# Edge-attention GNN layer on one core: a sort that ends with sets of 256 instead of full order, turned in three parts, with the node normalization on GpSimd and the weights' work moved into the sort

## Chip, cores and metric

One core of one Trainium2 chip. The metric is the device time of one execution in microseconds (us). The kernel before took 4249.82 us (median of 3 runs, 4244.15 to 4250.25).

## The reference

200,000 edges (src, dst) join 6,250 nodes of 64 features. Features are normalized over each row and cut at zero (h). Each edge takes `e = [h[src], h[dst]]`, and for each of 4 heads

```
a     = node_vec[dst] * exp(lrelu(gate_w2 @ lrelu(gate_w1 @ e)))
beta  = lrelu(msg_w2 @ lrelu(msg_w1 @ e))
out_h = segment_sum(a / segment_sum(a, src)[src] * beta, src)
```

The result is `x + mean over heads of out_h`. Sums go by `src`, and the order of edges inside a sum does not matter.

## The kernel before, in words

**Layout.** Edges are cut into 832 groups (GROUPS) of 256 (GROUP), each group with edges of one block of 128 source nodes only; a block whose edges don't fill its last group is filled up with pad edges. So the kernel must first bring the edges into an order by block. The key of an edge is one 32-bit word: block, a flag, the place of the source in its block (7 bits), and dst (13 bits). `key[0]` and `key[1]` are [128, 1664] tiles (T = 1664 = 832 * 2 columns).

**The sort (DVE, with PE and ACT).** It is a bitonic sort with the work ping-ponging between the two key tiles. DVE compares along the free dimension alone. A step is one minimum and one maximum over the whole tile (`step_merge`, L582, instructions L593 and L594; `begin_merge`, L597, for the first step of a phase, L606 and L607). First the rows of 128 are sorted in 7 phases, s = 1 to 7 (loop L633). Then come 11 column phases (PHASES_COL, loop L747): phase t has t steps along the 1664 columns, then a turn, then 7 steps along the 128 (done as columns of the turned tile), then a turn back. A turn is 13 transposes of 128x128 on PE into four PSUM banks (L949), each bank (512 columns, the last 128) copied back by ACT (L455). `PARTS` (L261) cuts the last step before a turn and the first one after it into columns 0 to 1024 and 1024 to 1664, so that PE begins with part one while DVE does part two, and DVE begins when the first two banks are back. There are 23 turns, numbered from 0.

**Work around the sort.** In order of time:
- SP loads src and dst (L286 to L289); DVE waits for all six transfers at once (L557), makes the block number in `key_i[0]` (L558), a bf16 copy of it (`blk_b`, L559), then the keys.
- ACT counts edges per block with 49 Sign activations over `blk_b` (L446), each with its sum.
- DVE does the row phases (s = 1 to 7), then the normalization's first half (mean and variance, L650 to L656), the largest absolute weight (L660 to L668), and waits for the counts (L671). It makes `count`, PE sums it over partitions (L925), DVE makes the pad keys (L691), and applies the normalization and cuts at zero (L678, L696 to L698). POOL has one `partition_all_reduce` of the weights' maximum (L379) and clears `acc` (L382, 13050 columns).
- SP stores the node rows to HBM (L305, L307), copies scaled weights (L314 to L317), and only then, in the order of its queue, issues the pad keys' transfer (L321), on which the fourth bank of turn 0 waits (L943).
- DVE scales and splits the weights (L704 to L726) and copies `blk_row`, the block of each group (L729, L730); turn 0 on PE waits for that copy (L941).
- After turn 22, DVE takes `place_t` (place in bf16, transposed layout, L762 to L765), `sdst` (dst, L768) and `splace` (place as float, L769, L770) from the sorted keys. SP stores `place_t` to HBM (L324, L327) and waits for both transfers before the first load of the main loop (L329).

**The main loop.** For each group g, SP loads the block's node rows and the places broadcast over partitions (L338, L339), POOL gathers the dst rows (L399) with indices copied out of `sdst` (L390) and multiplies by the attention weights (L406), DVE makes one-hot matrices (`pick` L777 and `leave` L817) and the low halves of fp16 splits (L783, L810), ACT makes the high halves, and PE does everything else in matmuls (L962 to L1020). Six slots, three to five groups in flight. Each engine runs the groups in a fixed order written out by hand. Inside a group, an edge's position doesn't matter as long as `place_t`, `sdst` and `splace` agree.

Of the kernel before, what the change touches and what calls it, by code (L numbers as in the profile page):

```python
# [5 lines left out]
F32 = mybir.dt.float32  # L6
# [23 lines left out]
SPLIT = 1024  # L30
# [13 lines left out]
def gnn_preln_kernel(nc, x, src, dst, node_vec, gate_w1, gate_w2, msg_w1, msg_w2, out):  # L44
# [36 lines left out]
    with ExitStack() as ctx:  # L81
# [49 lines left out]
        acc = sb("acc", [P, BUCKETS, VROW], F32)  # L131
        h32 = acc[:, :, :].rearrange("p b r -> p (b r)")[:, 0:BLOCKS * D].rearrange("p (b d) -> p b d", d=D)
# [8 lines left out]
        blk_b = sb("blk_b", [P, T], BF16)  # L141
        sign_sum = sb("sign_sum", [P, BUCKETS], F32)
        count = sb("count", [P, BLOCKS], F32)
        count_q = sb("count_q", [P, P], F32)
        pad_key = sb("pad_key", [P, P], I32)
# [41 lines left out]
        ps_s = ps_s_bank[:, 0:VCOLS]  # L187

        ps_pos = ps_b[:, 0, 0:64]
        ps_a_flat = [ps_a[c][:, :, :].rearrange("p a g -> p (a g)") for c in range(PAIRS)]  # L190
        ps_w = [ps_a[c][:, 0, :].rearrange("p (a e) -> p a e", a=2) for c in range(PAIRS)]
# [8 lines left out]
        s_ein = sem("s_ein")  # L200
        s_v = sem("s_v")
        s_var = sem("s_var")
        s_std = sem("s_std")
        s_wt = sem("s_wt")
# [56 lines left out]
        PARTS = ((0, SPLIT), (SPLIT, T))  # L261
# [20 lines left out]
        def _(sp):  # L282

            sp.wait_ge(s_pre, 2)
            for to, of in ((src_t, src), (dst_t, dst)):
                sp.dma_start(to[:, 0:X], of[0:P * X].rearrange("(q x) -> q x", x=X)).then_inc(s_ein, 16)  # L286
                sp.dma_start(to[0:REST_ROWS, X:T],
                             of[P * X:P * X + REST_ROWS * P].rearrange("(q x) -> q x", x=P)).then_inc(s_ein, 16)
                sp.dma_start(to[REST_ROWS:REST_ROWS + 1, X:X + REST - REST_ROWS * P],  # L289
                             of[P * X + REST_ROWS * P:E].rearrange("(q x) -> q x", q=1)).then_inc(s_ein, 16)  # L290
# [12 lines left out]

            sp.wait_ge(s_node, 1)
# [7 lines left out]
            for part in range(2):  # L312
# [7 lines left out]
            sp.wait_ge(s_padkey, 1)  # L320
            sp.dma_start(key[KEYS_IN][PAD_ROW:P, X:T], pad_key[PAD_ROW:P, :].bitcast(F32)).then_inc(s_padin, 16)  # L321
# [36 lines left out]
        def _(pool):  # L358
# [18 lines left out]

            pool.wait_ge(s_wmax, 1)
            pool.partition_all_reduce(w_all[:, :], w_abs[:, :], P, RMAX).then_inc(s_wmaxa, 1)  # L379

# [38 lines left out]
            for g in range(SLOTS):  # L419
                stage_index(g, 0, g)  # L420
            for g in range(SLOTS - 1):
                gather(g, g)
            for g in HEAD:
                step(0, g)
            with pool.Fori(1, LOOPS) as i:
                for u in range(SLOTS):
                    step(i, u)
# [4 lines left out]
        def _(act):  # L432
# [10 lines left out]
            for b in range(1, BUCKETS):  # L443
                if b > 2:
                    act.wait_ge(s_sign, b - 2)
                act.activation(sign_out[b % 2], blk_b[:, :], ACT.Sign, scale=2.0, bias=sign_bias[:, b:b + 1],  # L446
                               accum_out=sign_sum[:, b:b + 1]).then_inc(s_sign, 1)
            act.wait_ge(s_var, 1)
            act.activation(stat[:, 3, :], stat[:, 2, :], ACT.Sqrt).then_inc(s_std, 1)

# [6 lines left out]
            for n, k in enumerate(TURNED_TO):  # L457
                turned(n, k)

# [64 lines left out]
        def _(dve):  # L524
# [17 lines left out]
            dve.memset(node[:, :, :], 0.0)  # L542
# [14 lines left out]
            dve.wait_ge(s_ein, 96)  # L557
            link(dve.tensor_scalar(key_i[0], src_t, 7, None, ALU.logical_shift_right))  # L558
            dve.tensor_copy(blk_b[:, :], key_i[0]).then_inc(s_blk, 1)  # L559
            link(dve.scalar_tensor_tensor(key_i[1], key_i[0], float(P), src_t, ALU.mult, ALU.add))  # L560
# [4 lines left out]
            link(last)  # L565
            link(dve.tensor_tensor(key_i[1], key_i[0], dst_t, ALU.bitwise_or))
# [65 lines left out]
            k = KEYS_IN  # L632
            for s in range(1, PHASES_ROW + 1):  # L633
                for j in reversed(range(s)):
# [9 lines left out]
                    else:  # L644
                        compare_done(last)
                    k = 1 - k


            dve.wait_ge(s_xin, 16 * N_XIN)
            link(dve.tensor_reduce(stat[:, 0, :], xs[:, :, :], AX.X, ALU.add))  # L650
            link(dve.tensor_scalar(stat[:, 1, :], stat[:, 0, :], 1.0 / D, None, ALU.mult))
            link(dve.tensor_tensor(xc[:, :, :], xs[:, :, :],
                                   stat[:, 1, :].unsqueeze(2).to_broadcast([P, BLOCKS, D]), ALU.subtract))
            link(dve.tensor_tensor(h32[:, :, :], xc[:, :, :], xc[:, :, :], ALU.mult))
            link(dve.tensor_reduce(stat[:, 0, :], h32[:, :, :], AX.X, ALU.add))
            dve.tensor_scalar(stat[:, 2, :], stat[:, 0, :], 1.0 / D, EPS, ALU.mult, ALU.add).then_inc(s_var, 1)  # L656
# [3 lines left out]
            link(dve.tensor_copy(w2t[:, 0:VALS], ps_x[:, 0, :]))  # L660
# [8 lines left out]


            dve.wait_ge(s_sign, BLOCKS)  # L671
            link(dve.tensor_tensor(count[:, :], sign_sum[:, 0:BLOCKS], sign_sum[:, 1:BUCKETS], ALU.subtract))
            link(dve.tensor_scalar(count[:, :], count[:, :], 0.5, None, ALU.mult))
            dve.tensor_copy(count_q[:, PAD_ROW:PAD_ROW + 2 * BLOCKS].rearrange("p (b h) -> p b h", h=2),
                            count[:, :].unsqueeze(2).to_broadcast([P, BLOCKS, 2])).then_inc(s_count, 1)
            dve.wait_ge(s_std, 1)
            link(dve.reciprocal(stat[:, 4, :], stat[:, 3, :]))
            link(dve.tensor_tensor(xc[:, :, :], xc[:, :, :],  # L678
                                   stat[:, 4, :].unsqueeze(2).to_broadcast([P, BLOCKS, D]), ALU.mult))

            dve.wait_ge(s_total, 1)
            link(dve.tensor_scalar(grp_i[:, :], ps_s_bank[:, 0:BUCKETS], float(GROUP - 1), None, ALU.add))
            link(dve.tensor_scalar(grp_i[:, :], grp_i[:, :], GROUP.bit_length() - 1, None, ALU.logical_shift_right))
            link(dve.tensor_copy(groups[:, :], grp_i[:, :]))
            dve.scalar_tensor_tensor(need[:, :], groups[:, BLOCKS:BUCKETS], float(GROUP),
                                     ps_s_bank[:, BLOCKS:BUCKETS], ALU.mult, ALU.subtract)
            link(dve.tensor_tensor_scan(ends[:, :], ones[:, 0:BLOCKS], groups[:, 0:BLOCKS], 0.0, ALU.mult, ALU.add))
# [214 lines left out]
        def _(pe):  # L902
# [50 lines left out]
            for n in range(TURNS):  # L953
                turn(n, 1 - TURNED_TO[n])
# [119 lines left out]
```

## Time and profile before

| | us |
|---|---|
| median of 3 runs | 4249.82 |
| the profiled execution, its own time | 4244.12 |
| its span, first to last instruction | 4242.3 |
| PE busy | 3776.2 (89%) |
| DVE busy | 3916.2 (92%) |
| ACT busy | 3532.3 (83%) |
| POOL busy | 2779.5 (66%) |

The busy shares are means over stages with different limits. The span falls into a stage before the merges (to about 154 us), the merges of the sort (to about 484 us), the main loop and a tail (from about 4195 us). Read each stage for itself. Times in the timeline are counted from the span's start.

### The profile page before, as it was taken

Reading aid. Unit: us, or ns where it says so; the run is one execution under the profiler, and the core shown is the slowest. Engines: PE = TensorE matmul, PEld = TensorE weight load, DVE = VectorE, ACT = ScalarE, POOL = GpSimd, SP = SyncE. Lnnn points to the kernel's source line nnn. Section 1 sums busy time; section 2 is a strip of 40 time slices with the busy share of each in tenths; the row PEclk is TensorE's granted clock in tenths of the full one; section 3 lists DMA queues with packets and bytes.
Section 4 is the critical chain, followed back from the end, with each engine's and each line's share of the span. In section 5 each row is a group of like instructions: output and inputs, shape, how many; then the busy total and the mean of one; then the engine's idle time right before and its main releaser. Section 6 shows DMA issues by size and latency. Waiting matters only on the chain.

```text
span 4242.3 us, 171969 instructions
## 1 busy us (share of the span) xinstructions
PE 3776.2 (89%) x56072; PEld 3476.0 (82%) x56072; DVE 3916.2 (92%) x8079; ACT 3532.3 (83%) x7682; POOL 2779.5 (66%) x3344
## 2 busy tenths in 40 slices
PE   0221499999999999999999999999999999999995
PEld 0111399999999999999999999999999999999995
DVE  8788799999999999999999999999999999999998
ACT  7111399999999999999999999999999999999994
POOL 0100277777777777777777777777777777777773
PEclk9855699999999999999999999999999999999997
DMA  1300122222222222222222222222222222222232
GB/s 36 37 0 0 24 38 37 37 37 37 37 37 37 37 37 37 37 37 37 37 37 37 37 37 37 37 37 37 37 37 37 37 37 37 37 37 37 37 37 28
DMA packets 324383, 147.39 MB, mean 35 GB/s; under 512 B 187705, under 2 KB 297474, under 8 KB 324354
## 3 DMA queue, kind: packets, MB, share of 16 engines
q0 software_dynamic: 53248, 55.48, 11.8%
q1 hardware_dynamic: 270786, 91.55, 10.2%
q8 instruction: 14, 0.23, 0.0%
q14 instruction: 15, 0.12, 0.0%
q10 hardware_dynamic: 320, 0.00, 0.0%
HBM read 140.92 MB, written 5.33 MB: 34 GB/s over the span
## 4 chain that ended last, share of the span: by engine, by line
PE 88%; DVE 8%; ACT 2%; SPq 1%; issue 1%; POOL 0%; DMA 0%; POOLq 0%; DVEq 0%; ACTq 0%
PE ps_b L994 13%; PE ps_a L975 13%; PE ps_a L976 13%; PE ps_a L977 13%; PE ps_b L985 7%; PE ps_b L984 7%; PE ps_b L983 7%; PE ps_s L1019 6%; PE ps_s L1020 5%; DVE key L593 3%; DVE key L594 3%; PE ps_x L962 2%; PE ps_x L964 2%; PE ps_a L949 1%; ACT hid_lo L446 1%; ACT place_t L446 1%
## 5 line engine op out<-in xcount | busy, mean ns | idle before, releaser
L399 POOL DMA_INDIRECT rows<-node_d,idx x1664 | 1721.1, 1034 | 399.0 <-issue 298.0
L783 DVE SCALAR_TENSOR_TENSOR hid_lo<-ps_a,hid_hi 128x512 f16<-128x512 f32 x2496 | 1630.9, 684 | 28.5 <-ACT hid_hi L463 21.3
L463 ACT ACTIVATE hid_hi<-ps_a 128x512 f16<-128x512 f32 x2496 | 1391.3, 594 | 21.8 <-PE ps_a L977 1.4
L975 PE MATMUL ps_a<-feat,w_src 128*128 128x256 f16 x4992 | 1361.6, 273 | 1.3 <-DVE hid_lo L783 1.3
L976 PE MATMUL ps_a<-feat,w_dst 128*128 128x256 f16 x4992 | 1361.6, 273 | 0.0
L977 PE MATMUL ps_a<-feat,w_lo 128*128 128x256 f16 x4992 | 1361.6, 273 | 0.0
L406 POOL TENSOR_TENSOR vals<-beta,vals 128x512 f32<-128x512 f32 x832 | 870.2, 1046 | 541.8 <-DVE vals L801 534.7
L985 PE MATMUL ps_b<-w_hi,hid_lo 128*128 128x64 f16 (+1 forms) x9984 | 924.9, 183 | 0.0
L984 PE MATMUL ps_b<-w_lo,hid_hi 128*128 128x64 f16 (+1 forms) x9984 | 921.5, 183 | 0.0
L983 PE MATMUL ps_b<-w_hi,hid_hi 128*128 128x64 f16 (+1 forms) x9984 | 920.8, 183 | 0.0
L983 PEld LDWEIGHTS ps_b<-w_hi,hid_hi 128*128 128x128 f16 x9984 | 854.4, 97 | 10.8
L984 PEld LDWEIGHTS ps_b<-w_lo,hid_hi 128*128 128x128 f16 x9984 | 841.8, 97 | 10.8
L985 PEld LDWEIGHTS ps_b<-w_hi,hid_lo 128*128 128x128 f16 x9984 | 842.5, 97 | 0.0
L505 ACT ACTIVATE scaled<-ps_b 128x520 f32<-128x520 f32 x832 | 504.1, 606 | 213.6 <-PE ps_b L985 200.6
L826 DVE TENSOR_TENSOR beta<-ps_b,scaled 128x520 f32<-128x520 f32 x832 | 579.5, 697 | 63.8 <-ACT scaled L505 37.5
L470 ACT ACTIVATE feat<-ps_x 64x256 f16<-64x256 f32 x1664 | 618.8, 372 | 9.8
L810 DVE TENSOR_TENSOR vals_lo<-vals,vals_hi 128x524 fp32r<-128x524 f32 x832 | 586.8, 705 | 2.4 <-ACT vals_hi L478 2.4
L478 ACT ACTIVATE vals_hi<-vals 128x524 fp32r<-128x524 f32 x832 | 531.7, 639 | 53.9 <-POOL vals L406 31.7
L977 PEld LDWEIGHTS ps_a<-feat,w_lo 128*128 128x128 f16 x4992 | 488.8, 98 | 56.8
L975 PEld LDWEIGHTS ps_a<-feat,w_src 128*128 128x128 f16 x4992 | 488.8, 98 | 49.2 <-issue 0.9
L976 PEld LDWEIGHTS ps_a<-feat,w_dst 128*128 128x128 f16 x4992 | 488.8, 98 | 47.3
L1019 PE MATMUL ps_s<-vals_hi,leave 128*128 128x262 f32 x1664 | 510.9, 327 | 4.8 <-DVE acc L794 2.6
(167 smaller groups left out, 6411.7 us busy)
## 6 DMA issues: line engine op xcount, KB each, us to landing
place_bc<-place_d SPq DMA_DIRECT2D x832, 64.0 KB
hblk<-hsrc_d SPq DMA_DIRECT2D x832, 32.0 KB
rows<-node_d,idx POOLq DMA_INDIRECT x1664, 3.4
node_d<-node SPq DMA_DIRECT2D x1, 1625.0 KB, 21.4
hsrc_d<-node SPq DMA_DIRECT2D x2, 800.0 KB, 21.0
out_dram<-xc SPq DMA_DIRECT2D x1, 1536.0 KB
splace<-in_src_dram SPq DMA_DIRECT2D x1, 768.0 KB
sdst<-in_dst_dram SPq DMA_DIRECT2D x1, 768.0 KB
```

Of the source, the lines that this page charges most:

```text
L399: pool.indirect_dma_start(out=rows[:, u, t, :], out_offset=None, in_=node_d, in_offset=bass.IndirectOffsetOnAxis(ap=idx[:, u, t:t + 1], ax ...
L406: pool.tensor_tensor(vals[:, s, :, 0:VALS].rearrange("p t (h d) -> p t h d", d=D), beta[:, s, :, 0:VALS].rearrange("p t (h d) -> p t h d", ...
L463: act.activation(hid_hi[:, s, c, :, :], ps_a[c][:, :, :], ACT.Relu).then_inc(s_hids, 1)
L470: last = act.activation(feat[half, s, 2, :], ps_x[half, part, :], ACT.Copy)
L783: dve.scalar_tensor_tensor(hid_lo[:, s, c, :, :].rearrange("p a g -> p (a g)"), ps_a_flat[c], 0.0, hid_hi[:, s, c, :, :].rearrange("p a g ...
L975: pe.matmul(o, w1_src[:, 2 * c + k, :], feat[:, f, 0, :], start=True, stop=False)
L976: pe.matmul(o, w1_dst[:, 2 * c + k, :], feat[:, f, 1, :], start=False, stop=False)
L977: last = pe.matmul(o, w1_lo[:, 2 * c + k, :], feat[:, f, 2, :], start=False, stop=True)
L983: pe.matmul(o, x_hi, hi[:, a:b], start=False, stop=False, skip_group_check=True)
L984: pe.matmul(o, x_hi, lo[:, a:b], start=False, stop=False, skip_group_check=True)
L985: return pe.matmul(o, x_lo, hi[:, a:b], start=False, stop=stop, skip_group_check=True)
L1019: pe.matmul(ps_s[:, :], leave[:, s, t, :], vals_hi[:, s, t, :], start=(t == 0), stop=False)
```

## The change

1. **The sort stops early.** Only 10 full column phases; in the eleventh, the steps at distances 1024 down to 4 run as before, the one at distance 2 in two parts (`FINAL`), and the step at distance 1, the turn, the 7 row steps and the last turn go. Every pair of columns then holds the right 256 keys in no particular order. `sdst` and `splace` are read from the keys part by part, and one turn of `splace` on PE, copied by ACT, makes `place_t`. 21 turns and this one are left of 23.
2. **Turns in three parts** of 512, 512 and 640 columns (where a step's distance allows; otherwise 1024 and 640, or whole).
3. **Normalization on POOL.** Mean and variance by halving sums (6 `tensor_tensor` for each of two sums, of 49x32 down to 49x1 elements), the subtraction and the square (49x64 each), during DVE's row phases; after DVE's reciprocal, four instructions of 49x64: times the reciprocal, cut at zero, fp16 high half, fp16 low half. The zeroing of `node` is on POOL as well.
4. **Weights' work** moves: the largest weight after row phase s = 5, scaling w1 after s = 7 and ahead of the wait for the counts, the rest behind the pad keys.
5. **Inputs.** DVE waits for src alone, then for dst where it needs it; the int32 block numbers feed the Sign activations and the bf16 copy goes.
6. **SP's order.** The pad keys' transfer is issued ahead of the node stores. The stores of `place_t` are 512 columns ahead of the first six loads and the rest after them.
7. **PE and banks.** Weights' transposes and `blk_row`'s matmuls go to `ps_x` and a new bank `ps_e`; turn 0 no longer waits for `blk_row`, whose matmuls stand between turn 0 and turn 1 on PE and whose copy stands between column phases 1 and 2 on DVE. `ps_pos` is in the bank of the counts, so PE's sum of counts waits for ACT's copy of the positions, behind ACT's square root.

```diff
-        PARTS = ((0, SPLIT), (SPLIT, T))
+        PARTS = tuple((a, min(a + PART, T)) for a in (0, PART)) + ((2 * PART, T),)
...
-        for t in range(1, PHASES_COL + 1):
+        for t in range(1, PHASES_COL):
...
+        FINAL = ((0, PART), (PART, T))
+        LAST_STEP = TILES.bit_length() - 1
...
@@ sync
+            sp.wait_ge(s_padkey, 1)
+            sp.dma_start(key[KEYS_IN][PAD_ROW:P, X:T], pad_key[PAD_ROW:P, :].bitcast(F32)).then_inc(s_padin, 16)
+            sp.wait_ge(s_posn, 1)
             sp.wait_ge(s_node, 1)
             sp.dma_start(node_d.rearrange("(b p) r -> p b r", p=P), node[:, :, :]).then_inc(s_nout, 16)
...
             sp.wait_ge(s_place, 1)
-            sp.dma_start(place_d[0:SPLIT, :].rearrange("(a t) p -> t a p", t=P),
-                         place_t[:, 0:SPLIT // P, :]).then_inc(s_pout, 16)
-            sp.wait_ge(s_place, 2)
-            sp.dma_start(place_d[SPLIT:T, :].rearrange("(a t) p -> t a p", t=P),
-                         place_t[:, SPLIT // P:SB, :]).then_inc(s_pout, 16)
-            sp.wait_ge(s_pout, 32)
+            sp.dma_start(place_d[0:PART, :].rearrange("(a t) p -> t a p", t=P),
+                         place_t[:, 0:PART // P, :]).then_inc(s_pout, 16)
             sp.wait_ge(s_nout, 48)
             sp.wait_ge(s_blkrow, 1)
+            sp.wait_ge(s_pout, 16)
...
             for g in HEAD:
                 load(g, g % SLOTS)
+            sp.wait_ge(s_place, KEY_BANKS)
+            sp.dma_start(place_d[PART:T, :].rearrange("(a t) p -> t a p", t=P),
+                         place_t[:, PART // P:SB, :]).then_inc(s_pout, 16)
+            sp.wait_ge(s_pout, 32)
@@ gpsimd
+            pool.memset(node[:, :, :], 0.0).then_inc(s_ln, 1)
+            def row_sums(to, of):
+                width = D // 2
+                link(pool.tensor_tensor(halves[:, :, 0:width], of[:, :, 0:width], of[:, :, width:D], ALU.add))
+                while width > 2:
+                    width //= 2
+                    link(pool.tensor_tensor(halves[:, :, 0:width], halves[:, :, 0:width], halves[:, :, width:2 * width],
+                                            ALU.add))
+                link(pool.tensor_tensor(to, halves[:, :, 0:1].rearrange("p b o -> p (b o)"),
+                                        halves[:, :, 1:2].rearrange("p b o -> p (b o)"), ALU.add))
+            pool.wait_ge(s_xin, 16 * N_XIN)
+            row_sums(stat[:, 0, :], xs)
+            link(pool.tensor_scalar(stat[:, 1, :], stat[:, 0, :], 1.0 / D, None, ALU.mult))
+            link(pool.tensor_tensor(xc[:, :, :], xs[:, :, :],
+                                    stat[:, 1, :].unsqueeze(2).to_broadcast([P, BLOCKS, D]), ALU.subtract))
+            link(pool.tensor_tensor(h32[:, :, :], xc[:, :, :], xc[:, :, :], ALU.mult))
+            row_sums(stat[:, 0, :], h32)
+            pool.tensor_scalar(stat[:, 2, :], stat[:, 0, :], 1.0 / D, EPS, ALU.mult, ALU.add).then_inc(s_var, 1)
             pool.wait_ge(s_wmax, 1)
             pool.partition_all_reduce(w_all[:, :], w_abs[:, :], P, RMAX).then_inc(s_wmaxa, 1)
+            pool.wait_ge(s_rstd, 1)
+            link(pool.tensor_tensor(h32[:, :, :], xc[:, :, :],
+                                    stat[:, 4, :].unsqueeze(2).to_broadcast([P, BLOCKS, D]), ALU.mult))
+            link(pool.tensor_scalar(h32[:, :, :], h32[:, :, :], 0.0, None, ALU.max))
+            link(pool.tensor_copy(node_h[:, :, D:2 * D], h32[:, :, :]))
+            pool.tensor_tensor(node_h[:, :, 0:D], h32[:, :, :], node_h[:, :, D:2 * D], ALU.subtract).then_inc(s_node, 1)
             pool.wait_ge(s_node, 1)
             pool.memset(acc[:, :, :], 0.0).then_inc(s_clear, 1)
@@ vector
+            settle()
+            for a, z in FINAL:
+                compare_done(step_merge(k, a, z, 1 << LAST_STEP))
+                settle()
+                dve.tensor_scalar(sdst[:, a:z], key_i[1 - k][:, a:z], (1 << PLACE_BIT) - 1, None,
+                                  ALU.bitwise_and).then_inc(s_sdst, 1)
+                link(dve.tensor_scalar(splace_i[:, a:z], key_i[1 - k][:, a:z], PLACE_BIT, 255,
+                                       ALU.logical_shift_right, ALU.bitwise_and))
+                dve.tensor_copy(splace[:, a:z], splace_i[:, a:z]).then_inc(s_splace, 1)
```

DVE's order between the row phases and the merges is now: row phases 1 to 5; largest weight; row phases 6 and 7; exponents and w1 split; wait for the counts; `count`; `lin` scaled; wait for the sums; pad keys; reciprocal for POOL (`s_rstd`); group ends and `iota_group`; `lin_hi`, `lin_lo`, `w2t`, `w2_hi`, `w2_lo`; merges.

## Rows read from the trace of the kernel before

**Rows 1.** The page's chain of waits, shares of the span by engine.
```profile
PE 88%; DVE 8%; ACT 2%; SPq 1%; issue 1%; POOL 0%; DMA 0%; POOLq 0%; DVEq 0%; ACTq 0%
```
**Rows 2.** Windows: stretch, its length, then busy us (x instructions) of each engine.
```profile
17.86:76.57 58.71, 1.97 (x8) 1.57 (x8) 57.75 (x70) 58.71 (x71) 0.00 (x0) 1.00 0.01 3
90.72:94.17 3.45, 0.00 (x0) 0.00 (x0) 3.35 (x10) 3.45 (x5) 0.00 (x0) 1.00 0.00 0
124.75:128.67 3.92, 0.00 (x0) 0.00 (x0) 3.60 (x11) 0.00 (x0) 0.00 (x0) 1.00 1.25 95
128.67:131.70 3.03, 0.00 (x0) 0.00 (x0) 2.75 (x8) 0.00 (x0) 0.00 (x0) 1.00 1.41 78
154.11:463.61 309.50, 58.82 (x252) 50.86 (x252) 268.15 (x387) 38.49 (x79) 0.00 (x0) 0.56 0.00 0
505.00:4195.00 3690.00, 3687.47 (x55689) 3401.78 (x55687) 3463.51 (x7473) 3394.50 (x7473) 2750.17 (x3310) 1.00 0.24 37
```
**Rows 3.** Timeline of one turn: start us, duration us, engine line op.
```profile
197.76 0.69 DVE L593 TENSOR_TENSOR key<-key 128x512 f32<-128x512 f32 x1
...
198.97 0.48 DVE L593 TENSOR_TENSOR key<-key 128x320 f32<-128x320 f32 x1
...
199.11 2.82 PE L949 MATMUL ps_a<-ident,key 128*128 128x128 f32 x12 [5.36 <-DVE key L594]
...
200.26 0.60 ACT L455 ACTIVATE key<-ps_a 128x512 f32<-128x512 f32 x1 [5.92 <-PE ps_a L949]
...
201.75 0.69 DVE L593 TENSOR_TENSOR key<-key 128x512 f32<-128x512 f32 x1 [1.89 <-ACT key L455]
...
203.88 1.02 DVE L593 TENSOR_TENSOR key<-key 128x832 f32<-128x832 f32 x1
```
**Rows 4.** Timeline of the start, on DVE and ACT.
```profile
10.88 1.03 DVE L558 TENSOR_SCALAR key<-splace 128x1664 int32<-128x1664 int32 x1 [5.03 <-DMA sdst<-in_dst_dram]
...
13.05 1.28 ACT L446 ACT_TABLE_LOAD   x1 [13.05 <-DVE blk_b L559]
```
**Rows 5.** Timeline between the row phases and the merges.
```profile
96.09 0.21 DVE L672 TENSOR_TENSOR count<-sign_sum 128x49 f32<-128x49 f32 x1 [1.92 <-ACT hid_lo L446]
...
113.72 10.97 POOL L382 MEMSET acc<- 128x13050 f32 x1 [19.03 <-DVE node L700]
113.73 10.98 DVE L705 CAST w_expf<-w_exp 128x3 f32<-128x3 int32 x1
...
147.29 0.70 SPq L321 DMA_DIRECT2D key<-pad_key  x1
151.77 0.47 PE L949 MATMUL ps_b<-ident,key 128*128 128x128 f32 x1 [12.78 <-DMA key<-pad_key]
```
**Rows 6.** Timeline from the distance-2 step of phase 11 to the main loop.
```profile
463.61 1.03 DVE L593 TENSOR_TENSOR key<-key 128x832 f32<-128x832 f32 x1
...
486.10 0.37 SPq L327 DMA_DIRECT2D place_d<-place_t  x1
...
489.51 0.39 SPq L338 DMA_DIRECT2D hblk<-hsrc_d  x1
...
492.97 0.29 DVE L777 TENSOR_SCALAR pick<-place_bc,iota_col 128x256 f16<-128x256 bf16 x1 [3.23 <-DMA place_bc<-place_d]
...
494.80 0.37 PE L962 MATMUL ps_x<-pick,hblk 128*128 128x256 f16 x1 [8.71 <-DVE pick L777]
```
**Rows 7.** DVE and POOL in the main loop: timeline, then groups (600 to 4100 us).
```profile
512.83 0.95 DVE L777 TENSOR_SCALAR pick<-place_bc,iota_col 128x256 f16<-128x256 bf16 x1
...
1597.94 0.42 DVE L817 TENSOR_TENSOR leave<-iota_row,splace 128x256 fp32r<-128x256 f32 x1
...
1597.88 0.50 POOL L390 COPY idx<-sdst 128x2 int32 x1
...
L406 POOL TENSOR_TENSOR vals<-beta,vals 128x512 f32<-128x512 f32 x789 | 825.3, 1046 | 497.5 <-DVE vals L801 497.5
...
L390 POOL COPY idx<-sdst 128x2 int32 x788 | 165.6, 210 | 4.4
```

More of the change, by code:

```diff
@@ L187, in gnn_preln_kernel @@
         ps_s = ps_s_bank[:, 0:VCOLS]
[L189 removed]
+        ps_e = ps("ps_e", [P, 512])
+        ps_pos = ps_s_bank[:, P:P + 64]
         ps_a_flat = [ps_a[c][:, :, :].rearrange("p a g -> p (a g)") for c in range(PAIRS)]
[L191 removed]
+        ps_x_flat = ps_x[:, :, :].rearrange("p a g -> p (a g)")
+        ps_w = [bank.rearrange("p (a e) -> p a e", a=2) for bank in (ps_x[:, 0, :], ps_x[:, 1, :], ps_e[:, 0:2 * P])]
+        ps_w2 = ps_e[:, 2 * P:2 * P + VALS]
+        ps_blk = [ps_x_flat[:, 0:GROUPS // 2], ps_e[:, 0:GROUPS // 2]]
         ps_k = [*ps_a_flat, ps_b[:, 0, :]]
@@ L458, in _ @@
                 turned(n, k)
+            for bank in range(KEY_BANKS):
+                a, z = bank * 512, min((bank + 1) * 512, T)
+                act.wait_ge(s_turn, TURNS * KEY_BANKS + bank + 1)
+                act.activation(place_t[:, a // P:z // P, :].rearrange("p b t -> p (b t)"), ps_k[bank][:, 0:z - a],
+                               ACT.Copy).then_inc(s_place, 1)
             def relu(g, s, c):
@@ L646, in _ @@
                     k = 1 - k
[L649 to L656, printed above, removed]
+                return k
+            k = KEYS_IN
+            for s in range(1, PHASES_ROW - 1):
+                k = row_phase(k, s)
             dve.wait_ge(s_wt, 2 + PAIRS)
-            link(dve.tensor_copy(w2t[:, 0:VALS], ps_x[:, 0, :]))
+            link(dve.tensor_copy(w2t[:, 0:VALS], ps_w2))
             dve.wait_ge(s_win, 16 * (N_WIN + HEADS))
@@ L676, in _ @@
[L676 to L687, printed above, removed]
-            dve.tensor_tensor(need[:, :], need[:, :], pad_c[:, :], ALU.add)
-            link(dve.tensor_scalar(pad_act[:, :], iota_row[:, :], sigma[:, 0:1], None, ALU.mult))
@@ L726, in _ @@
             dve.tensor_tensor(w2_lo[:, :], w2t[:, :], w2_hi[:, :], ALU.subtract).then_inc(s_wcopy, 1)
-            dve.wait_ge(s_blkp, 1)
-            dve.tensor_copy(blk_row[:, 0:GROUPS // 2], ps_a_flat[0][:, 0:GROUPS // 2])
-            dve.tensor_copy(blk_row[:, GROUPS // 2:GROUPS], ps_a_flat[1][:, 0:GROUPS // 2]).then_inc(s_blkrow, 1)
             def merge_step(k, first, d, turn=None, leaves=False):
-                parts = PARTS if (turn is not None or leaves) and 2 * d <= SPLIT else ((0, T),)
+                if (turn is None and not leaves) or 2 * d > 2 * PART:
+                    parts = ((0, T),)
+                elif 2 * d >= PART:
+                    parts = ((0, 2 * PART), (2 * PART, T))
+                else:
+                    parts = PARTS
                 if turn is None:
@@ L746, in _ @@
             turn = 0
-            for t in range(1, PHASES_COL + 1):
+            for t in range(1, PHASES_COL):
                 k = TURNED_TO[turn]
@@ L927, in _, with turn @@
                       start=True, stop=True).then_inc(s_total, 1)
+            def turn(n, k):
+                for bank in range(KEY_BANKS):
+                    if n == 0 and bank == 0:
+                        pe.wait_ge(s_part, 1)
+                    elif n == 0 and bank == KEY_BANKS - 1:
+                        pe.wait_ge(s_padin, 16)
+                    elif n > 0 and bank < len(PARTS):
+                        pe.wait_ge(s_part, 1 + len(PARTS) * (n - 1) + bank + 1)
+                    for c in range(bank * 512, min((bank + 1) * 512, T), P):
+                        last = pe.transpose(ps_k[bank][:, c - bank * 512:c - bank * 512 + P], key[k][:, c:c + P],
+                                            ident[:, :])
+                    last.then_inc(s_turn, 1)
+            turn(0, 1 - TURNED_TO[0])
             pe.wait_ge(s_past, 1)
@@ L933, in _ @@
                 half = slice(k * (GROUPS // 2), (k + 1) * (GROUPS // 2))
[L934 removed]
+                last = pe.matmul(ps_blk[k], steps[:, :], iota_group[:, half], start=True, stop=True)
             last.then_inc(s_blkp, 1)
[L937 to L954 removed]
+            for n in range(1, TURNS):
+                turn(n, 1 - TURNED_TO[n])
+            for bank in range(KEY_BANKS):
+                if bank < len(FINAL):
+                    pe.wait_ge(s_splace, bank + 1)
+                for c in range(bank * 512, min((bank + 1) * 512, T), P):
+                    last = pe.transpose(ps_k[bank][:, c - bank * 512:c - bank * 512 + P], splace[:, c:c + P],
+                                        ident[:, :])
+                last.then_inc(s_turn, 1)
             def features(g, i, u):
```

135 lines of the change are left out of this document (70 added, 65 removed).

## Prediction

> **What bounds the kernel now.** I read the chain of waits first: PE holds 88% of it, DVE 8% [rows 1]. The windows say where. In the main loop PE is busy 3687.47 of 3690 us [rows 2], and the change touches nothing in it: same instructions, operands of the same size. So every gain or loss lies in the some 500 us ahead of it, where DVE is the bound: 57.75 us busy in the 58.71 of the row phases, 268.15 in the 309.50 of the merges [rows 2]. Between the two, from 76.57 to 154.11, lie 77.5 us in which the sort stands still for the normalization, the counts and the weights. The one turn shown [rows 3] stands for all 22 in the merges: DVE issues its last minimum for part one at 197.76, PE starts at 199.11, the first bank is back at 200.86, the second lets DVE resume at 201.75 after 1.89 us of idling, and the next whole step begins at 203.88, 6.12 after the start.
>
> **Part 1, the start.** DVE waited for src and dst until 10.88 [rows 4]. src alone is half of those bytes: it lands between 5.4 and 10.88. I take 7.2, because two small transfers now go ahead of it. With the cast that goes (1.06), ACT's first Sign and the keys both come 4.8 us earlier. Sign is 49 instructions on ACT, ending at 96.09 [rows 5]; I expect 91.3, at the same rate on int32 as on bf16. DVE has ahead of that wait: start at 13.0, row phases 58.7, largest weight 3.45, exponents and w1 split 3.92 and some 0.4 [rows 2], together 79.4. So it has **11.9 us of slack**.
>
> **Part 2, from the counts to the merges, nothing held up.** From 91.3: `count` 0.7; meanwhile ACT loads the square root's table (a load was 1.28 [rows 4]) and copies the positions, until 93.1, and PE's sums (1.1) come at 94.3; six short DVE steps to the pad keys (2.0), 96.3. The pad transfer took 4.48 us from issue to PE [rows 5], and nothing is queued ahead of it now: 100.8, bank back at 101.6. DVE does group ends and the rest of the weights meanwhile, some 3.9 (3.03 of it in rows 2), until 100.2. The first step of column phase 1 then ends at 102.8, against 154.11. PE must do `blk_row`'s matmuls (3.1) ahead of turn 1, which costs 3.4 of this. **Gain 47.9.** The normalization's twelve DVE instructions, the 10.98 us in which a three-element cast was stuck behind POOL's clearing of `acc` [rows 5], and the wait for the pad keys behind SP's stores are what goes.
>
> **Part 3, turns in three.** From rows 3: 256-element halves at 0.34 apart (0.61 for 512 and 0.40 for 320, so 1.1 ns an element) let PE start 0.81 after the step's start instead of 1.35. First bank back 1.75 later, at 2.57; the others 0.86 apart, the last at 4.56. DVE: part one 2.60, part two 3.46, part three 4.59 to 5.47. Next step at 5.50, against 6.12: 0.62 a turn, 0.8 where four instructions follow (less idle to fill), 0.5 and 0.4 for phases 9 to 11 whose distances don't allow it. Over the turns from 2 to 20 that is 12.6; the copy of `blk_row` falls into a gap that is now 0.27 long and takes 0.85 back. **Gain 11.8.**
>
> **Part 4, the end of the sort.** From the distance-2 step (463.61) to PE's first matmul of the loop (494.80) are 31.2 us [rows 6]. New: 256 elements twice and the three conversions of 512 columns, 2.0; PE and ACT as in a turn, 1.8 to 3.8; store, 3.41 from issue to the first load [rows 6], 7.3; second load issued at 7.7 and 3.03 to `pick` [rows 6], 10.8; PE at 11.2. The dst gathers start at about 1.6 and are earlier than that. Gain 20.0, and 1.2 because the second group no longer waits for its rows. The stores of the other columns now hold SP once, for about 3.4, behind the first six loads. A load is two issues of some 0.4 and a register read, under 2 us, a group of the loop 4.4 (3690 over 832 groups), and six groups are loaded ahead, so they cost nothing; without that cover they would cost their 3.4 once. **Gain 21.2.** Sum of parts 2 to 4: **80.9**.
>
> **Part 5, POOL beside DVE.** This is what the change pays with. POOL's work: two sums of 3087 elements, subtraction and square of 3136 each, 12446 elements of two inputs. The one such row is `vals` in the main loop, 1046 ns for 512 [rows 7], so 2.04 ns an element: 25.4 us, 25.8 with two tiny ones. The second half has two of 3136 with two inputs (12.8) and two with one. For those, clearing `acc` (10.97 for 13050, 0.84 ns, no input [rows 5]) and `vals` (two inputs) are the bounds, 2.6 and 6.4 each; one input lies between, 4.5: 21.8 together.
> Do they hold DVE up? Three rows speak. A cast of three elements took 10.98 beside the 10.97 of POOL's clearing [rows 5]. `pick` took 0.95 instead of 0.29 when it came behind POOL's `vals` [rows 6, 7]. And an index copy of POOL, 0.21 in the mean, took 0.50 when it met `leave`, a DVE operation with two SBUF inputs, and ended at 1598.38, just after `leave` (1598.36) [rows 7]. The last says that minima and maxima, which have two SBUF inputs too, and POOL's readings exclude each other. No row shows the other direction, DVE behind POOL, for them. Bounds: 0 (they run side by side), and all of POOL's time.
> The Trainium skill (SBUF — State Buffer, section Who interferes with whom) says of exactly this pair that whichever issues first holds the shared port for its whole instruction. By that rule the sum is the upper bound, by a rule for casts and scalars alone it is the lower one in the row phases.
> I take the upper bound, since the copy row is the nearest. First half: DVE runs its row phases from 13.0, POOL from about 17. Each POOL operation gets in at a gap between two steps, so DVE loses 25.8 less the 3.4 in which its reductions of weights run (one input): 22.4; the slack of 11.9 covers part: **10.5 lost**. Second half, from the reciprocal on: group ends and weights on DVE, in order, ahead of the merges, nothing to cover them but 1.6 us (pad keys, turn gaps): **20.2 lost**. Clearing `acc` only writes; I put it at nothing, as it falls beside minima and maxima; if it comes a moment earlier, it costs its 11 (a rival).
>
> **Sum.** 80.9 - 30.7 = 50.2 us. Against the profiled execution's own 4244.1: **4194**. The median of the runs is 5.7 above that execution, within their spread. A measurement of this kernel can tell about 0.2% (8.5 us) from no change.
>
> **Rivals.**
> - *Only casts and scalar operations are held* (the first two rows of part 5 alone). Row phases run free, but the chain of the second half has five such operations in order, each waiting for a POOL instruction. Loss 20: 4183. For it: no row has a minimum held by POOL. Against: the copy row. 0.25.
> - *Clearing `acc` catches the last cast.* DVE gets one or two operations in between two of POOL's, so `w2_hi`'s cast can be left over when POOL's clearing begins, as in the kernel before. Forecast plus 11: 4205. For: the 10.98 row, where POOL's clearing and the cast began 0.01 apart and POOL won. Against: it hangs on which of two starts comes first. 0.25.
> - *Nothing is held up at all* (POOL's operations slip into DVE's gaps): 4163. Against: rows 5 and 7. 0.07.
> - *Slower: POOL is far slower on these shapes.* Its inner rows are 32, 16, down to 1 element, where `vals` has rows of 64. Losses grow as 23.1 us per ns of an element's price, less 5.9 with the clearing caught: break-even at 3.75 ns, and at 4.5 ns 4261. The place is the row phases and the start of the merges, and POOL's normalization would end behind the Signs. For: one POOL shape is all that the trace shows. Against: three quarters of the elements have rows of 32 or 64. 0.05.
>
> **How the numbers follow.** My forecast as it stands 0.35, the rivals as given, 0.03 for what I don't see. The likeliest is 4194. The range takes in the first two rivals and some 9 us for POOL's one-input price (2.6 to 6.4, twice) and for src's landing, **4172 to 4214**. Faster by over 0.2% in all but the slow rival and part of the rest: 0.94; same 0.02; slower 0.04.
>
> **What would show it.** Minima of 2 to 7 us in the row phases beside POOL's `tensor_tensor` (forecast), or all at 1.02 (first rival). The wait for counts gone or near 0 (forecast), or some 12 us (DVE free). `iota_group`, `lin_hi` and `w2t` at several us each; `w2_hi` at 11 or not. Idle ahead of a turn's first part near 0.3 instead of 1.89. PE's first `ps_x` matmul 11 us after the distance-2 step. The main loop within 3 us of its length; if it is not, the whole argument misses.

## The result, and the profile after

The changed kernel took 4204.38 us (median of 4 runs, 4198.47 to 4205.05), the kernel before 4250.03 beside it (4 runs, 4244.15 to 4250.48): ratio 0.9893, 95% interval 0.9876 to 0.991. The profiled execution took 4205.05 by its own time, with a span of 4203.1; before it was 4244.12 and 4242.3. So the two traces differ by 39.2 us of span.

The forecast said 4194 with a range of 4172 to 4214. The time lies in the range, 10 to 11 us above the forecast, where the second rival stood (POOL's clearing of `acc` catches a weights' instruction, 4205).

The page of the kernel after, engine totals and the chain that ended last:

```profile
PE 3778.6 (90%) x56059; PEld 3473.3 (83%) x56059; DVE 3935.3 (94%) x8135; ACT 3533.0 (84%) x7679; POOL 2877.7 (68%) x3365
...
PE 89%; DVE 9%; ACT 0%; issue 0%; DMA 0%; DVEq 0%; POOLq 0%; POOL 0%; SPq 0%
```

DVE is busy for 19 us more than before although its sort has less to do: minima that take several times their length count as busy. The share alone would mislead. The windows of the kernel after (us, then busy and instructions of PE, PEld, DVE, ACT and POOL; granted TensorE clock; DMA share; GB/s): the row phases with the largest weight between them, the stretch behind the reciprocal, the merges (cut at the same events as in [rows 2]) and the main loop:

```profile
13.06:97.72 84.66, 5.03 (x21) 4.38 (x21) 83.61 (x78) 79.70 (x97) 33.40 (x17) 1.00 0.06 14
106.00:140.00 34.00, 0.64 (x2) 0.18 (x1) 33.86 (x7) 0.87 (x2) 33.53 (x5) 1.00 0.40 32
144.88:441.25 296.37, 59.40 (x258) 51.58 (x256) 277.41 (x475) 39.09 (x80) 0.00 (x0) 0.55 0.07 8
505.00:4125.00 3620.00, 3620.00 (x54561) 3334.95 (x54559) 3411.38 (x7330) 3331.90 (x7331) 2745.97 (x3258) 1.00 0.24 37
```

The second line is the one to stop at: from 106 to 140, DVE is "busy" 33.86 of 34.00 us with seven instructions, beside five of POOL. The timeline of that stretch (start, duration, engine, line, operation) shows what they are:

```profile
105.47 0.46 DVE L772 RECIPROCAL stat<-stat 128x49 f32<-128x49 f32 x1
105.59 0.71 SPq L320 DMA_DIRECT2D key<-pad_key  x1
...
106.03 5.44 POOL L429 TENSOR_TENSOR acc<-xc,stat 128x3136 f32<-128x3136 f32 x1 [34.22 <-DVE stat L772]
106.08 5.45 DVE L774 TENSOR_TENSOR ends<-ends,ident 128x49 f32<-128x49 f32 x1
...
111.57 8.18 POOL L431 TENSOR_SCALAR acc<-acc 128x3136 f32<-128x3136 f32 x1
...
111.81 8.38 DVE L776 TENSOR_SCALAR iota_group<-iota_group,end_col 128x832 f32<-128x832 f32 x1
...
128.89 10.97 POOL L436 MEMSET acc<- 128x13050 f32 x1
...
129.04 11.24 DVE L780 TENSOR_SCALAR w2t<-w2t,power 128x256 f32<-128x256 f32 x2
140.31 0.30 DVE L781 CAST w_hi<-w2t 128x264 f16<-128x264 f32 x1
```

Each DVE instruction starts some 0.05 to 0.3 us behind one of POOL and ends just after it: 49 elements in 5.45 us, the scaling of `w2t` in 11.24 behind the clearing of `acc`. With `lin_hi` (2.88) and `lin_lo` (6.09) between them, this chain takes 35.5 us from the reciprocal to the first minimum of phase 1 (141.00).

The row phases, same columns:

```profile
6.91 1.03 DVE L622 TENSOR_SCALAR blk_i<-splace 128x1664 int32<-128x1664 int32 x1 [3.86 <-DMA splace<-in_src_dram]
...
17.17 3.74 POOL L407 TENSOR_TENSOR acc<-xs 128x1568 f32<-128x1568 f32 x1 [10.68 <-DMA pos_rows<-in_node_vec_dram]
17.49 3.89 DVE L671 SCALAR_TENSOR_TENSOR key<-key 128x416 f32<-128x416 f32 x1
...
28.20 5.52 POOL L419 TENSOR_TENSOR xc<-xs,stat 128x3136 f32<-128x3136 f32 x1
28.34 5.83 DVE L672 SCALAR_TENSOR_TENSOR key<-key 128x416 f32<-128x416 f32 x1
...
33.80 5.64 POOL L421 TENSOR_TENSOR acc<-xc 128x3136 f32<-128x3136 f32 x1
...
34.20 6.12 DVE L658 TENSOR_TENSOR key<-key 128x832 f32<-128x832 f32 x1
...
101.72 0.20 DVE L751 TENSOR_TENSOR count<-sign_sum 128x49 f32<-128x49 f32 x1
```

A maximum of 0.59 takes 5.83 behind POOL's 5.52, a minimum of 1.02 takes 6.12 behind POOL's square of 5.64. `count` has no idle time ahead of it: at 101.72 the Signs had been done for 10.6 us.

One turn, to be read beside [rows 3]:

```profile
202.41 0.43 DVE L658 TENSOR_TENSOR key<-key 128x256 f32<-128x256 f32 x1
...
203.23 2.82 PE L1004 MATMUL ps_a<-ident,key 128*128 128x128 f32 x12 [12.34 <-DVE key L659]
...
204.38 0.60 ACT L514 ACTIVATE key<-ps_a 128x512 f32<-128x512 f32 x1 [12.91 <-PE ps_a L1004]
205.01 0.29 DVE L671 SCALAR_TENSOR_TENSOR key<-key 128x128 f32<-128x128 f32 x1 [0.36 <-ACT key L514]
...
207.95 1.02 DVE L658 TENSOR_TENSOR key<-key 128x832 f32<-128x832 f32 x1
```

DVE idles 0.36 us instead of 1.89. And the end of the sort, beside [rows 6]: PE's first matmul of the loop comes 10.99 us after the step at distance 2.

```profile
441.25 0.42 DVE L658 TENSOR_TENSOR key<-key 128x256 f32<-128x256 f32 x1
...
448.16 0.39 SPq L351 DMA_DIRECT2D hblk<-hsrc_d  x1
...
452.24 0.37 PE L1034 MATMUL ps_x<-pick,hblk 128*128 128x256 f16 x1 [2.89 <-issue]
```

**The span cut at the same events.** The forecast's column is worked from its own parts: 47.9 + 3.4 less 10.5 and 20.2 in the first row, 11.8 less 3.4 in the second. Group 20 is the twentieth group of the loop, taken at its own `ps_x<-pick` matmul; "the first twenty groups" below are this stretch.

| stretch | before | after | gain | forecast |
|---|---|---|---|---|
| start to the end of the first step of phase 1 | 154.11 | 144.88 | 9.2 | 20.6 |
| merges, to the step at distance 2 | 309.50 | 296.37 | 13.1 | 8.4 |
| to PE's first `ps_x<-pick` matmul | 31.19 | 10.99 | 20.2 | 20.0 |
| from there to the same of group 20 | 84.12 | 82.08 | 2.0 | 1.2 |
| group 20 to the last group | 3604.37 | 3609.79 | -5.4 | 0 |
| tail | 59.04 | 59.03 | 0.0 | 0 |
| sum | | | 39.2 | 50.2 |

### The profile page after: what moved, and what is told of

Read it like the earlier page. It is cut to its first block, busy times and chain, and to the rows that moved or that the text cites. A ratio compares the mean times of both kernels' runs of the same rounds, so it can differ in the third digit from the quotient of the medians.

```text
span 4203.1 us, 172018 instructions
## 1 busy us (share of the span) xinstructions
PE 3778.6 (90%) x56059; PEld 3473.3 (83%) x56059; DVE 3935.3 (94%) x8135; ACT 3533.0 (84%) x7679; POOL 2877.7 (68%) x3365
## 3 DMA queue, kind: packets, MB, share of 16 engines
q1 hardware_dynamic: 270786, 91.55, 10.5%
## 4 chain that ended last, share of the span: by engine, by line
PE 89%; DVE 9%; ACT 0%; issue 0%; DMA 0%; DVEq 0%; POOLq 0%; POOL 0%; SPq 0%
PE ps_b L1066 13%; PE ps_a L1047 13%; PE ps_a L1049 13%; PE ps_a L1048 13%; PE ps_b L1055 7%; PE ps_b L1057 7%; PE ps_b L1056 7%; PE ps_s L1091 7%; PE ps_s L1092 5%; DVE key L658 3%; DVE key L659 3%; PE ps_x L1034 2%; PE ps_x L1036 2%; PE ps_a L1004 1%; DVE key L672 0%; DVE key L671 0%
## 5 line engine op out<-in xcount | busy, mean ns | idle before, releaser
L453 POOL DMA_INDIRECT rows<-node_d,idx x1664 | 1757.5, 1056 | 402.7 <-issue 304.2
L1055 PEld LDWEIGHTS ps_b<-w_hi,hid_hi 128*128 128x128 f16 x9984 | 855.5, 97 | 10.9
L1056 PEld LDWEIGHTS ps_b<-w_lo,hid_hi 128*128 128x128 f16 x9984 | 842.7, 97 | 10.9
```

Source lines behind the costliest of these rows:

```text
L453: pool.indirect_dma_start(out=rows[:, u, t, :], out_offset=None, in_=node_d, in_offset=bass.IndirectOffsetOnAxis(ap=idx[:, u, t:t + 1], ax ...
L1055: pe.matmul(o, x_hi, hi[:, a:b], start=False, stop=False, skip_group_check=True)
L1056: pe.matmul(o, x_hi, lo[:, a:b], start=False, stop=False, skip_group_check=True)
```

## Experiments

All but the last two kernels were timed once. A single time is good to some 6 us, because the main loop has two lengths 5.4 us apart (below). So I read PE's first `ps_x<-pick` matmul, 452.24 in the kernel after, which lies ahead of the loop.

**Clearing `acc` later.** POOL waits with the clearing until DVE's last split of weights is done.

```diff
+            pool.wait_ge(s_wcopy, 1)
             pool.memset(acc[:, :], 0.0).then_inc(s_clear, 1)
```

> The changed kernel with the clearing of acc behind the weights' last product, so beside minima and maxima instead of w2t and w2_hi. If an instruction of POOL that only writes doesn't hold comparisons: minima at 1.02 beside the 11 us of clearing, w2t at 0.6 for the two, and PE's first matmul of the loop 11 us earlier, at 441. If POOL holds every DVE instruction: one minimum of 11 us instead, and 452.

Measured: 441.30, 10.9 earlier, and 4194.24 us. The timeline:

```profile
128.92 0.60 DVE L781 TENSOR_SCALAR w2t<-w2t,power 128x256 f32<-128x256 f32 x2
...
130.45 10.99 POOL L437 MEMSET acc<- 128x13050 f32 x1 [1.74 <-DVE w_lo L783]
...
130.54 0.39 DVE L673 SCALAR_TENSOR_TENSOR key<-key 128x128 f32<-128x128 f32 x1
...
137.54 1.02 DVE L659 TENSOR_TENSOR key<-key 128x832 f32<-128x832 f32 x1
```

The scaling takes 0.60 instead of 11.24, and the clearing itself runs just as long beside minima and maxima, none of which is slower for it. So the clearing cost its 10.9 us where it stood, and this is the kernel that the forecast described. That its time is the forecast's to the microsecond is partly luck, as other terms missed in both directions (next section).

**No first half.** Mean and variance are left out (`xc` and the variance are set to constants), so that POOL has one short instruction in the row phases; DVE's part is unchanged.

```diff
-            row_sums(stat[:, 0, :], xs)
...
-            pool.tensor_scalar(stat[:, 2, :], stat[:, 0, :], 1.0 / D, EPS, ALU.mult, ALU.add).then_inc(s_var, 1)
+            link(pool.memset(xc[:, :, :], 0.5))
+            pool.memset(stat[:, 2, :], 1.0).then_inc(s_var, 1)
```

> The changed kernel without the mean and the variance (xc is filled with 0.5 and the variance with 1 instead, by instructions that only write). Exclusion: the row phases are 22.7 us shorter, DVE waits about 12 for the last Sign, and PE's first matmul of the loop comes 10.6 us earlier, at 441.6, because the Signs end at 91.1 as before. If something else than POOL's reading lengthens the row phases (the transfers into the core at that time, say), they stay long and it comes at 452.

Measured: 442.64, 9.6 earlier, 4194.19 us. DVE's waits from 60 to 110 us:

```profile
DVE count L746 <- ACT hid_lo L496: 12.1, 1, 12.1
```

DVE is through 12.1 us before the Signs (the slack was put at 11.9), where it was 10.6 behind them after. So POOL's first half costs DVE 12.1 + 10.6 = 22.7, of which the slack hides more than half. Of the 10.6, 1.0 does not reach PE's first matmul: PE's sums now wait for ACT, which loads the square root's table only behind the Signs, and DVE waits 1.53 us for them instead of 0.53:

```profile
94.07 0.21 DVE L756 TENSOR_SCALAR grp_i<-ps_s 128x50 int32<-128x50 f32 x1 [1.53 <-PE ps_s L987]
```

**No second half.** The four instructions after the reciprocal are left out, and with them the normalized rows.

```diff
-            link(pool.tensor_tensor(h32[:, :, :], xc[:, :, :],
-                                    stat[:, 4, :].unsqueeze(2).to_broadcast([P, BLOCKS, D]), ALU.mult))
...
+            pool.memset(node_h[:, 0:1, 0:1], 0.0).then_inc(s_node, 1)
```

> The changed kernel without the four instructions of the normalization's second half (node rows stay at zero but for the positions). Exclusion: DVE's chain behind the reciprocal loses the 22.6 us of the four and keeps the 11 of the clearing, which now begins at once and catches iota_group: PE's first matmul of the loop at 430. If the four cost less than their time, since DVE would have waited for the pad keys' bank anyway (until 110.9): DVE must then still wait, and it comes at 432 to 436.

Measured: 430.88, 21.4 earlier, 4187.90 us. The clearing comes at once and catches the next scalar operation:

```profile
106.04 10.97 POOL L432 MEMSET acc<- 128x13050 f32 x1
...
106.45 11.01 DVE L772 TENSOR_SCALAR iota_group<-iota_group,end_col 128x832 f32<-128x832 f32 x1
```

So 21.4 is the price of the second half alone, with the 11 of the clearing on top in both kernels. Of these 21.4, 4.0 come back in the first twenty groups (last section).

**Apart.** DVE waits at the row phases until POOL has the variance, and after the reciprocal until POOL has cleared `acc`, so that the two never run together there.

```diff
+            dve.wait_ge(s_var, 1)
...
             dve.reciprocal(stat[:, 4, :], stat[:, 3, :]).then_inc(s_rstd, 1)
+            dve.wait_ge(s_clear, 1)
```

> The changed kernel, with DVE waiting for the end of POOL's first half ahead of the row phases, and for POOL's clearing of acc behind the reciprocal, so that none of POOL's normalization runs beside a comparison. Exclusion (whoever comes second stands still for the whole instruction of the other): POOL's instructions take what they took beside DVE (3.7 us for 49x32, 5.5 and 5.6 for 49x64, 8.2 for the cut at zero, 3.0 and 5.9 after it), and all of DVE's steps take 0.92 to 1.02 us. PE's first matmul of the loop comes about 15 us later than the 452.2 of the changed kernel: some 11 in front of the counts, 3.5 for the chain of weights that was done in the gaps. Sharing (both slow each other down by halving the port): POOL's instructions are a third to a half shorter when alone, the cut at zero above all (some 3 us), and the first matmul comes at 450 or earlier.

Measured: 463.53, 11.3 later (15 were expected), 4216.26 us. Groups of POOL's instructions by form (busy us, mean ns; idle before), the kernel after first:

```profile
L431 POOL TENSOR_SCALAR acc<-acc 128x3136 f32<-128x3136 f32 x1 | 8.2, 8177 | 0.1
L421 POOL TENSOR_TENSOR acc<-xc 128x3136 f32<-128x3136 f32 x1 | 5.6, 5638 | 0.1
L410 POOL TENSOR_TENSOR acc<-acc 128x784 f32<-128x784 f32 x2 | 4.6, 2310 | 0.2
L410 POOL TENSOR_TENSOR acc<-acc 128x98 f32<-128x98 f32 x2 | 1.6, 796 | 0.2
```

and with DVE standing still:

```profile
L431 POOL TENSOR_SCALAR acc<-acc 128x3136 f32<-128x3136 f32 x1 | 8.2, 8177 | 0.1
...
L421 POOL TENSOR_TENSOR acc<-xc 128x3136 f32<-128x3136 f32 x1 | 5.4, 5412 | 0.1
L410 POOL TENSOR_TENSOR acc<-acc 128x784 f32<-128x784 f32 x2 | 3.7, 1858 | 0.2
...
L410 POOL TENSOR_TENSOR acc<-acc 128x98 f32<-128x98 f32 x2 | 0.7, 349 | 0.2
```

Neither expectation came out whole: the long instructions take the same beside DVE as alone, as exclusion said, but the short ones are shorter alone. Two things follow. A long POOL instruction holds DVE and loses next to nothing itself, while the short ones wait for DVE in turn and take up to 2.3 times as long (0.80 instead of 0.35): the two engines alternate. And alternating is better than taking turns as wholes: POOL's first half takes 28 us alone, and beside it DVE lost 22.7. In the second half, where POOL's instructions are all long, keeping apart costs only 2.0 more (37.5 us from the reciprocal to the first minimum instead of 35.5).

**Turns in two parts again**, with all else as after.

```diff
-        PARTS = tuple((a, min(a + PART, T)) for a in (0, PART)) + ((2 * PART, T),)
+        PARTS = ((0, 2 * PART), (2 * PART, T))
...
```

> The changed kernel with the turns in two parts again (1024 and 640 columns). If the third part gave what the two traces say, between the first whole step of phase 1 and the distance-2 step of phase 11 it takes 306 us instead of 292.9, the idle time before a turn's first part is 1.89 again, and PE's first matmul of the loop comes 13 us later, at 465. Rival: part of the 13.6 came from the shorter idle of the earlier turns alone; then under 10.

Measured: 466.25, 14.0 later. By the last whole maximum before a turn and the first whole minimum after it, most turns take 7.44 or 7.17 us here and in the kernel before, alternately, and 6.60 or 6.46 in three parts. The sum over turns 2 to 20 is 13.6. The time, 4212.40, is only 7.4 above 4205.05, since this loop is the short one (-5.4) and the first twenty groups took 1.2 less.

**Both stores of `place_t` ahead of the first load.**

```diff
-            sp.wait_ge(s_pout, 16)
+            sp.wait_ge(s_place, KEY_BANKS)
+            sp.dma_start(place_d[PART:T, :].rearrange("(a t) p -> t a p", t=P),
+                         place_t[:, PART // P:SB, :]).then_inc(s_pout, 16)
+            sp.wait_ge(s_pout, 32)
...
             for g in HEAD:
                 load(g, g % SLOTS)
-            sp.wait_ge(s_place, KEY_BANKS)
...
```

> The changed kernel with both stores of the places ahead of the first load. The last three banks of place_t are there at 449.9, the store and its landing take 3.4, then the first load: PE's first matmul of the loop 4.7 to 5.3 us later, at 457, and the end of the run as much later. If the loads can't be used before something else is ready (the dst rows), nothing changes.

Measured: 457.63, 5.4 later. The first twenty groups then take 0.75 less (81.33 against 82.08). If all of that were the late store, the split would still be worth some 4.6. Whether it is stays open, as this stretch also varies between kernels that leave the store where it was (80.65 without the first half, 80.84 in two parts, 82.13 with the later clearing). The whole time, 4204.37, says nothing: its loop is the short one.

**The normalization on DVE**, twice. In the first version all of it: sums by `tensor_reduce`, the first half behind the row phases (in the slack), the second behind the pad keys; POOL only clears `acc`, after the weights.

```diff
+            link(dve.tensor_reduce(stat[:, 0, :], xs[:, :, :], AX.X, ALU.add))
...
+            link(dve.tensor_tensor(xc[:, :, :], xc[:, :, :],
+                                   stat[:, 4, :].unsqueeze(2).to_broadcast([P, BLOCKS, D]), ALU.mult))
+            link(dve.tensor_scalar(h32[:, :, :], xc[:, :, :], 0.0, None, ALU.max))
...
-            pool.tensor_scalar(stat[:, 2, :], stat[:, 0, :], 1.0 / D, EPS, ALU.mult, ALU.add).then_inc(s_var, 1)
...
+            pool.wait_ge(s_wcopy, 1)
```

> The changed kernel with the normalization on DVE again: the first half behind the row phases, the second behind the pad keys, and the clearing of acc behind the weights. Nothing of POOL runs beside the chain. If the loss beside POOL is what the trace shows (10.6 ahead of the counts, 33.6 behind the reciprocal), it goes, and the normalization costs DVE 14.1 less the 12 of slack ahead of the counts and 12.1 behind the pad keys: PE's first matmul of the loop at 425, 27 us earlier, and the time 4177. If POOL's work was cheap and DVE's is not, no gain.

Measured: 424.26, 28.0 earlier; 4178.22 us (median of 5, 4175.01 to 4180.95) against 4246.22 for the kernel before (9 runs), ratio 0.9835, interval 0.9821 to 0.9848. The clearing stands behind the weights here too; against the kernel that has only that (441.30), the normalization on DVE is worth 17.0 of the 28.0.

In the second, ACT cuts at zero and makes the fp16 high half while it would wait for the pad keys' bank, and DVE makes the low half behind the first step of phase 1.

```diff
+                    if n == 0 and bank == KEY_BANKS - 1:
+                        act.wait_ge(s_rstd, 1)
+                        act.activation(h32[:, :, :], xc[:, :, :], ACT.Relu)
+                        act.activation(node_h[:, :, D:2 * D], xc[:, :, :], ACT.Relu).then_inc(s_relu, 1)
...
+                if t == 1:
+                    dve.wait_ge(s_relu, 1)
+                    dve.tensor_tensor(node_h[:, :, 0:D], h32[:, :, :], node_h[:, :, D:2 * D],
+                                      ALU.subtract).then_inc(s_node, 1)
...
```

> As e_norm_dve, but the cut at zero and the fp16 high half are made by ACT between the third and the fourth bank of turn 0, and the low half by DVE behind the first step of column phase 1, where DVE waits for the row's product on PE and turn 1 anyway. PE's first matmul of the loop at 417.6, the time 4170, 1.9% below the kernel before. If ACT's two passes hold up the fourth bank of turn 0 (they end at about 107), the first step of phase 1 moves with them and it is 420 to 422.

Measured: 417.32, 34.9 earlier (24.0 against the kernel with only the later clearing); 4172.20 us (median of 5, 4166.84 to 4173.60), ratio 0.982, interval 0.9807 to 0.9834, the best of all. Its timeline:

```profile
97.34 3.42 DVE L754 TENSOR_TENSOR xc<-xc,stat 128x3136 f32<-128x3136 f32 x1
...
100.80 2.82 ACT L482 ACTIVATE acc<-xc 128x3136 f32<-128x3136 f32 x1 [2.62 <-DVE xc L754]
...
101.45 0.65 DVE L759 TENSOR_SCALAR iota_group<-iota_group,end_col 128x832 f32<-128x832 f32 x1
...
103.52 2.81 ACT L483 ACTIVATE node<-xc 128x3136 f16<-128x3136 f32 x1
...
106.23 0.25 ACT L486 ACTIVATE key<-ps_b 128x128 f32<-128x128 f32 x1
...
107.95 3.42 DVE L794 TENSOR_TENSOR node<-acc,node 128x3136 f16<-128x3136 f32 x1
```

The multiplication that takes POOL 5.44 and holds DVE for all of it is 3.42 on DVE itself; ACT's two passes hold nobody (`iota_group` 0.65 beside them, 8.38 beside POOL).

## Why the prediction was right, and where it missed

**Part 5, POOL beside DVE.** The mechanism, that minima and maxima are held by POOL's reading instructions, was right in both halves, against the first rival: minima were held for several us each. The copy row of [rows 7] pointed to it, but thinly: of the 788 copies 14 took over 0.3 us, and the others were at most 0.28. It is the experiments that settle it. The rule of the Trainium skill (SBUF — State Buffer, section Who interferes with whom) that whichever of the two issues first holds the port for its whole instruction agrees: 5.83 behind 5.52, 6.12 behind 5.64.

First half: 22.4 forecast and 22.7 measured of DVE's time, 10.5 and 10.6 left behind the Signs. This agreement is partly luck, as both terms of 25.8 less 3.4 were off. POOL's work takes 28.0 alone, not 25.8; and nothing of the 3.4 was saved beside the reductions of weights, as POOL's last instruction of the half ended at 51.17 and the reductions began at 68.06. What DVE kept, 28.0 less 22.7 or 5.3 us, it did in turn with POOL's short instructions, which waited for it. Second half: 20.2 forecast, 21.4 by the experiment without it.

**The step that failed** is the sentence that put the clearing of `acc` at nothing "as it falls beside minima and maxima". It fell beside a scalar operation. The forecast let DVE finish its weights before POOL got that far; but each held DVE instruction ends with POOL's, so DVE gets one or two in between and has some left when POOL's last one ends. Ten DVE instructions stand behind the reciprocal, four of POOL; six of the ten had got through, and the seventh, the first half of `w2t`'s scaling, was caught for most of the 11.24 that the two halves took. The second rival said this and 4205, only with `w2_hi`'s cast, the instruction behind the scaling, as the one caught. Counting the ten against the four would have given it more than its 0.25.

**POOL's prices.** Two inputs: 2.04 ns an element from `vals`, measured 5.44 us for 3136, 1.74 ns. One input: 4.5 us for each of two, with bounds of 2.6 and 6.4. The cast took 3.03, the cut at zero 8.18, outside the bounds. The errors nearly cancel: 22.6 for the four instead of 21.8. For the fourth rival (POOL far slower) nothing speaks; its condition would have been twice the price measured.

**Parts 1 to 4.** Start: DVE's first row step at 13.08 (13.0 forecast), Signs ended 91.09 (91.3). First stretch with the second rival's 11 included: 9.6 forecast, 9.2 measured. End of the sort: 20.2 against 20.0, PE at 10.99 (11.2). The merges were mis-sized twice, to the same side, 4.7 us together: a turn saves 0.85 or 0.71 where 0.62 and a few 0.8 were taken (13.6 over the turns after the first instead of 11.8), and `blk_row`'s matmuls were put at 3.4, but turn 1 is only some 0.5 longer than before, because PE does them (141.22 to 144.33) while DVE is in the step before it (141.00 to 144.88). In the loop's start the second group no longer waits for its rows: it begins 2.02 behind the first instead of 3.27, the 1.2 of the forecast.

**The main loop.** The forecast demanded its length within 3 us. From group 20 on it is 5.4 longer, so this sign failed, and the agreement of the total with the second rival (39.2 and 39.2) is partly luck: the 4.7 too little in the merges and 0.8 in the loop's start were taken by the loop. The change is not what lengthens it, as far as the runs show. From group 20 to the last, all ten traces have one of two lengths, 3604.37 (before, two parts, store first, normalization with ACT) or 3609.79 (the other six), the same to 0.01 us. In the groups of PE's matmuls from 600 to 4100 us one row differs by more than 1 ns in the mean; it is shown for before, after, and the last experiment in this order:

```profile
L1019 PE MATMUL ps_s<-vals_hi,leave 128*128 128x262 f32 x1578 | 484.1, 327 | 0.0
```

```profile
L1091 PE MATMUL ps_s<-vals_hi,leave 128*128 128x262 f32 x1576 | 488.8, 331 | 0.0
```

```profile
L1078 PE MATMUL ps_s<-vals_hi,leave 128*128 128x262 f32 x1578 | 484.1, 327 | 0.0
```

The runs of the kernel before cluster in the same way (nine runs: 4243.97 to 4244.29 four times, 4249.48 to 4251.48 four times, 4246.22 once), so one kernel seems to have both. What selects the length stays open. It means that the profiled execution of before was at its short end and that of after at its long one: the medians differ by 45.7, the traces by 39.2, and the forecast, made against that execution, is 4200 against the median of before. Like against like, the change is worth 45.7 at the short end (4244.15 and 4198.47) and as much by the medians; the table has 44.6 of it ahead of group 20, where the forecast had 50.2.

## What to carry to other kernels

Work on GpSimd is not free beside VectorE: when GpSimd reads SBUF beside minima, maxima, casts or scalar operations of VectorE, expect VectorE to lose about the sum of GpSimd's durations (22.7 of 28.0 and 21.4 of 22.6 us here), less what fits between its short instructions, and move the work there only if VectorE has that much slack. Count the slack at each place: here 12 us stood against 22.7 in the first half and nearly nothing against 21.4 in the second, and the same arithmetic on VectorE and ScalarE, with the later clearing, let PE start the loop 34.9 us earlier, 10.9 of it by the clearing alone. A long clearing with no input is harmless beside minima and maxima and takes 11 us beside one cast or scalar operation, so tie its start to the last of those.

## What was not expected of the hardware

- POOL's cut at zero (`tensor_scalar`, maximum with 0, 3136 float32) takes 8.18 us with DVE standing still too, 2.6 ns an element, more than a `tensor_tensor` of two inputs (5.44) and nearly three times a cast of the same elements (2.80 alone).
- In the two kernels with normalization on DVE and in the one without a second half, the first twenty groups took 4.0, 3.6 and 4.0 us longer than after (86.08, 85.69 and 86.13 against 82.08). POOL stood for 7.4, 7.0 and 7.4 us ahead of its first `vals`, and the profile shows nothing that it waited for. The waits of the last version from 417 to 440 us (engine, line, releaser: us, times, longest), then the first `vals` of the kernel before:

```profile
POOL vals L428 <- issue: 7.0, 1, 7.0
```

```profile
512.67 1.04 POOL L406 TENSOR_TENSOR vals<-beta,vals 128x512 f32<-128x512 f32 x1 [7.12 <-issue]
```

  So the kernel before has the pause too, and part of what the change gained in the first twenty groups may be that it went: DVE had the input ready at 510.71, 1.96 us before POOL began. What these four kernels have in common, and the other six do not share, is that POOL runs none of the four instructions of the second half between its `partition_all_reduce` and the loop. In the other six POOL waits for DVE ahead of its first `vals`, 2.8 us in the shortest case, which leaves no room for 7. Why the pause comes was not tried. An estimate from 85.69 against 82.08: without it the best version would gain another 3.6 us.
